# Keeping every pair's stacked queries and keys in SBUF, splitting the work of the parts over three engines, and moving the zero fill and the weights

**Profiler page.** The page is one execution under the profiler, slowest core; times in us unless marked ns, Lnnn a source line. Parts: engine busy times, 40 slices in busy tenths (PEclk is TensorE's granted clock), DMA queues, the critical chain, the costliest instruction groups (busy, mean ns, idle before and its releaser), DMA issues.

```text
span 294.2 us, 7076 instructions
## 1 busy us (share of the span) xinstructions
PE 207.6 (71%) x1953; PEld 163.2 (55%) x1953; DVE 164.8 (56%) x577; ACT 128.1 (44%) x327; POOL 128.4 (44%) x372
## 2 busy tenths in 40 slices
PE   0087632068888886988879698841079999999981
PEld 0086521045565554655556465431079999999971
DVE  6959998025557554575745558245025565646550
ACT  2057740044445444435435344412046667565640
POOL 1453441000112463574636557666232656565542
PEclk9997995555555565555555757555559999999998
DMA  6696799503635425363361631510321222222000
GB/s 175 195 334 187 175 310 307 141 2 111 109 111 99 120 41 109 110 146 111 74 141 52 132 108 40 177 39 18 101 63 37 74 58 75 63 68 64 24 7 0
DMA packets 31391, 31.68 MB, mean 108 GB/s; under 512 B 2803, under 2 KB 27252, under 8 KB 31360
## 3 DMA queue, kind: packets, MB, share of 16 engines
q1 hardware_dynamic: 29040, 26.73, 34.8%
q0 software_dynamic: 1504, 3.17, 3.5%
q10 hardware_dynamic: 816, 1.42, 1.7%
HBM read 18.61 MB, written 12.95 MB: 107 GB/s over the span
## 4 chain that ended last, share of the span: by engine, by line
PE 40%; DMA 18%; issue 12%; DVE 11%; POOL 6%; SPq 4%; ACT 3%; DVEq 2%; POOLq 1%; ACTq 1%
DMA qk<-qk_stacked 14%; PE bank L975 7%; PE bank L856 6%; PE scoresT L959 4%; PE scores L959 4%; PE scores L968 4%; SPq L369 3%; PE scores L835 3%; PE scoresT L968 3%; PE scoresT L845 3%; PE bank L864 2%; DMA qk_stacked<-parts_sb 2%; PE bank L923 2%; DVE w_sb L664 1%; PE bank L920 1%
## 5 line engine op out<-in xcount | busy, mean ns | idle before, releaser
L672 DVE TENSOR_REDUCE rowmax<-scores 128x8 f32<-128x1024 f32 x32 | 39.0, 1219 | 33.8 <-PE scores L835 33.8
L548 ACT ACTIVATE probsT<-scoresT 128x1024 f32<-128x1024 f32 x32 | 32.8, 1024 | 25.9 <-PE scoresT L845 25.8
L508 POOL DMA_INDIRECT out<-final,numbers x23 | 22.6, 984 | 31.5 <-DVE final L795 28.6
L856 PE MATMUL bank<-probsT,vpad 128*32 128x128 f32 x512 | 34.1, 415 | 1.9 <-ACT probsT L548 1.8
L554 ACT COPY maxT<-bank 24x128 bf16<-24x128 bf16 x32 | 8.2, 255 | 59.2 <-PE bank L884 59.2
L466 POOL TENSOR_TENSOR var<-mv,eps 128x1 f32<-128x1 f32 x16 | 3.1, 191 | 65.3 <-DVE mv L697 65.2
L845 PE MATMUL scoresT<-qk 51*128 51x128 bf16 x256 | 19.1, 298 | 11.1 <-DMA qk<-maxT 11.1
L835 PE MATMUL scores<-qk 48*128 48x128 bf16 x256 | 19.1, 299 | 11.1 <-DMA qk<-qk_stacked 5.6
L975 PE MATMUL bank<-w_sb,ctx_all 128*128 x184 | 25.5, 281 | 1.2 <-DVE final L795 1.2
L856 PEld LDWEIGHTS bank<-probsT,vpad 128*32 128x32 f32 x512 | 18.8, 157 | 9.8 <-issue 5.7
L975 PEld LDWEIGHTS bank<-w_sb,ctx_all 128*128 128x128 f32 x184 | 22.3, 191 | 2.4 <-issue 1.4
(11 more groups left out here) (176 smaller groups left out, 508.4 us busy)
## 6 DMA issues: line engine op xcount, KB each, us to landing
qk<-qk_stacked SPq DMA_DIRECT2D x16, 384.0 KB, 6.3
w_sb<-w SPq DMA_DIRECT2D x8, 512.0 KB, 3.5
qk_stacked<-w_sb SPq DMA_DIRECT2D x4, 768.0 KB, 7.6
qk_stacked<-parts_sb SPq DMA_DIRECT2D x4, 768.0 KB, 7.5
tile_rows<-empty SPq DMA_DIRECT2D x1, 2967.0 KB, 11.1
got<-tile_rows SPq DMA_DIRECT2D x23, 129.0 KB, 2.1
w_sb<-w SPq DMA_DIRECT2D x8, 256.0 KB, 3.8
qk<-maxT SPq DMA_DIRECT2D x64, 3.0 KB
```

The costliest lines, as they stand in the source:

```text
L508: g.indirect_dma_start(out, bass.IndirectOffsetOnAxis(numbers[k][:, :], 0), final[k][:, :], None, bounds_check=TOKENS - 1, oob_is_err=Fals ...
L548: a.activation(probsT[g][:, :, :, :].rearrange("k h j q -> k (h j q)"), scoresT[:, :, :].rearrange("k h q -> k (h q)"), ACT.Exp, scale=flo ...
L672: v.tensor_reduce(rowmax[w][:, g, :, 0, :], scores[:, :, :].rearrange("t h (j k) -> t h j k", j=QUAD), X, ALU.max).then_inc(max_ok, 1)
L856: last = t.matmul(bank[4][32 * j:32 * j + 32, f * S:(f + 1) * S], vpad[u][:, 4 * f + j, :], probsT[g][:, h, j, :], start=True, stop=True)
```

**Starting point.**

| | before |
|---|---|
| time, median of 3 runs | 295.94 us |
| span of the profiled execution | 294.2 us |
| TensorE, VectorE, ScalarE, GpSimd busy | 207.6, 164.8, 128.1, 128.4 us |
| a stack's write to memory, 768 KB, median from issue to landing | 7.5 us |
| a stack's load, 384 KB an issue, median from issue to landing | 6.3 us |
| zero fill of the tile rows, 2967 KB in one transfer | 11.1 us |
| share of the loads of stacks in the chain that ended last | 13.5% |
| granted TensorE clock, 75 to 90 us / 215 to 294 us | 0.50 / 0.95 |
| DMA, 40 to 60 us | 236 GB/s, engines 0.86 busy |

**Reference program.**

```python
x = x + attention(layernorm(x), ctx, ctx, Wq, bq, Wk, bk, Wv, bv, Wo, bo)   # softmax(q k / sqrt(8)) v
x = x + ffn(layernorm(x), ...)

def ffn(x):                                 # top1 = argmax of the router's softmax
    for i in range(8):
        a, g = split(x @ w1[i] + b1[i])
        y = (a * sigmoid(g)) @ w2[i] + b2[i]
        out = out + where(top1 == i, y, 0.0)
```

**Change tried.** One buffer `qk_all` holds the stacks of all 8 pairs. The three parts of each value are made once: ScalarE writes the high part from PSUM, VectorE subtracts it from the projection, ScalarE rounds the rest to the middle part, and GpSimd makes the low part. Where a part stands in several slots of the stack, the transfer to memory repeats it. Rows of -1 come from one small tile, by transfer. Five pairs are written and read back ahead of the first slot, the last three in slots -1, 0 and 1. The zero fill is cut into 23 transfers in slots -1 to 4, and each expert's weights are loaded in one of the slots 6 to 13. The loops are written out, the statistics of x are taken four batches at a time, and the context arrives in two transfers.

```diff
-        qk = [sb(f"qk{c}", [128, 2, HALF, 2 * S], bf16) for c in range(2)]
+        qk_all = sb("qk_all", [128, PAIRS, 2, HALF, 2 * S], bf16)
...
-            def write_parts(pair, u, half, out_sem):
-                sp.wait_ge(parts_ok, 2 * pair + 2)
-                dst = qk_dram[bass.ds(pair, 1), :, :, :, :, :].rearrange(
-                    "o q (r d) p i t -> (d p i) (o q r) t", r=SLOTS)
-                sp.dma_start(dst, parts(u, half)).then_inc(out_sem, 16)
+            def write_parts(pair):
+                sp.wait_ge(parts_ok, pair + 1)
+                for r, n, a in ((0, 3, 0), (3, 2, 1), (5, 1, 2)):
+                    to = qk_dram[pair, :, HD * r:HD * (r + n), :, :, :].rearrange("q (r d) p i t -> q (d p i) r t", d=HD)
+                    sp.dma_start(to[0], parts(pair)[:, 0, 0:n, :]).then_inc(qk_out[pair], 16)
+                    sp.dma_start(to[1], parts(pair)[:, 1, a:a + 1, :].to_broadcast([128, n, 2 * S])
+                                 ).then_inc(qk_out[pair], 16)
...
+            def load_qk(pair):
+                sp.wait_ge(qk_out[pair], 6 * 16)
                 for h in range(2):
+                    sp.dma_start(qk_all[64 * h:64 * h + ROWS, pair, :, :, :].rearrange("k q i t -> k q (i t)"),
+                                 qk_dram[pair, :, :, h, :, :].rearrange("q k i t -> k q (i t)")).then_inc(qk_in[pair], 16)
...
-            sp.dma_start(tiles_dram.rearrange("(j s) w -> s j w", s=S),
-                         empty[:, :].unsqueeze(1).to_broadcast([S, TILES, WIDTH])).then_inc(tiles_empty, 16)
-            for u in range(2):
-                write_parts(u, u, 0, first_out)
-            sp.wait_ge(first_out, 32)
-            load_qk(0, 0)
-            with sp.Fori(1, PAIRS // 2 - 1) as i:
-                for u in range(2):
-                    write_parts(2 * i + u, u, i, qk_out)
-            write_parts(PAIRS - 2, 0, PAIRS // 2 - 1, qk_out)
-            sp.wait_ge(qk_in, 32)
-            load_qk(1, 1)
-            write_parts(PAIRS - 1, 1, PAIRS // 2 - 1, qk_out)
-
-            sp.wait_ge(qk_out, 16 * (PAIRS - 2))
+            for pair in range(5):
+                write_parts(pair)
+                if pair:
+                    load_qk(pair - 1)
+            load_qk(4)
...
             def slot_fn(b, p, u, c, now, nxt, prev, prev2, route):
-                if now and u == 0 and not (isinstance(p, int) and p in (0, PAIRS - 1)):
-                    sp.wait_ge(qk_in, 32 * (p + 1))
-                    wait(sp, b_mm, 2 * b)
-                    load_qk(p + 1, 1 - c)
-                if now and u == 1:
-                    load_expert(p)
-                if isinstance(b, int) and b == B - 1:
+                if nxt:
+                    load_max(b, 0)
+                if -1 <= b <= 1:
+                    write_parts(b + 6)
+                if nxt:
+                    load_max(b, 1)
+                if -1 <= b <= 1:
+                    load_qk(b + 6)
+                if -1 <= b <= 4:
+                    for j in range(4 * (b + 1), min(4 * (b + 2), TILES)):
+                        empty_tile(j)
+                if 6 <= b < 6 + E:
+                    load_expert(b - 6)
+                if b == 6 + E:
                     sp.dma_start(b2_sb[:, :], b2.partition_broadcast(128)).then_inc(in_ffn, 16)
-                if nxt:
-                    for g in range(2):
-                        load_max(b, 1 - u, c if u == 0 else 1 - c, g)
...
+            def low(pair):
+                pool.wait_ge(mid_ok, pair + 1)
+                g.tensor_tensor(parts(pair)[:, :, 2, :], resid[pair % 2][:, :, :], parts(pair)[:, :, 1, :],
+                                ALU.subtract).then_inc(parts_ok, 1)
...
+            def high(pair):
+                u = pair % 2
+                for q, bias in ((0, bq_sb), (1, bk_sb)):
+                    act.wait_ge(P_mm, 2 * pair + q + 1)
+                    a.activation(parts(pair)[:, q, 0, :], bank[2 + 2 * q + u][:, 0:2 * S], ACT.Identity,
+                                 bias=bias[:, 0:1]).then_inc(high_ok, 1)
...
+            def mid(pair):
+                act.wait_ge(resid_ok, pair + 1)
+                a.copy(parts(pair)[:, :, 1, :], resid[pair % 2][:, :, :]).then_inc(mid_ok, 1)
...
-            def split(pair, u, half):
-                s = parts(u, half)
-
-                dve.wait_ge(high_ok, pair + 1)
-                v.tensor_copy(s[:, 1:6:2, :], high[u][:, 0:1, :].to_broadcast([128, 3, 2 * S]))
-                v.tensor_copy(s[:, 6:9, :], high[u][:, 1:2, :].to_broadcast([128, 3, 2 * S]))
-                dve.wait_ge(resid_ok, pair + 1)
-                v.tensor_copy(s[:, 0:10:9, :], resid[u][:, :, :])
-                dve.drain()
-                v.tensor_tensor(s[:, 2:12:9, :], resid[u][:, :, :], s[:, 0:10:9, :], ALU.subtract
-                                ).then_inc(parts_ok, 1)
-                v.tensor_copy(s[:, 4:11:6, :], s[:, 0:10:9, :]).then_inc(parts_ok, 1)
+            def residue(pair):
+                u = pair % 2
+                wait(dve, parts_ok, pair - 1)
+                for q, bias in ((0, bq_sb), (1, bk_sb)):
+                    dve.wait_ge(high_ok, 2 * pair + q + 1)
+                    last = v.scalar_tensor_tensor(resid[u][:, q, :], bank[2 + 2 * q + u][:, 0:2 * S], bias[:, 0:1],
+                                                  parts(pair)[:, q, 0, :], ALU.add, ALU.subtract)
+                last.then_inc(resid_ok, 1)
```

More of the change, by code:

```diff
@@ L100, in xattn_ffn, with parts @@
         rstd1 = sb("rstd1", [128, B])
-        staged = [sb(f"staged{u}", [128, 4, D]) for u in range(2)]
+        staged = [sb(f"staged{u}", [128, 2, D]) for u in range(2)]
         stagedT = [sb(f"stagedT{u}", [128, 4 * S]) for u in range(2)]
-        qkf = [sb(f"qkf{u}", [128, 2, 2 * S]) for u in range(2)]
         resid = [sb(f"resid{u}", [128, 2, 2 * S]) for u in range(2)]
[L105 to L110, removed]
-        qk = [sb(f"qk{c}", [128, 2, HALF, 2 * S], bf16) for c in range(2)]
+        minus = sb("minus", [PARTS, HALF * 2 * S], bf16)
+        def parts(pair):
+            words = 2 * PARTS * S
+            return w1_sb[:, pair * words:(pair + 1) * words].bitcast(bf16).rearrange(
+                "k (q a t) -> k q a t", q=2, a=PARTS)
+        qk_all = sb("qk_all", [128, PAIRS, 2, HALF, 2 * S], bf16)
         rowmax = [sb(f"rowmax{u}", [128, 2, 2, PARTS, QUAD]) for u in range(2)]
@@ L181, in xattn_ffn @@
         P_mm, V_mm = sem("P_mm"), sem("V_mm")
-        qkf_ok, high_ok, v_ok = sem("qkf_ok"), sem("high_ok"), sem("v_ok")
-        resid_ok, parts_ok = sem("resid_ok"), sem("parts_ok")
-        first_out, qk_out = sem("first_out"), sem("qk_out")
+        high_ok, resid_ok, mid_ok, parts_ok, v_ok = (
+            sem(n) for n in ("high_ok", "resid_ok", "mid_ok", "parts_ok", "v_ok"))
+        qk_out = [sem(f"qk_out{p}") for p in range(PAIRS)]
         step_done, places_found = sem("step_done"), sem("places_found")
-        qk_in = sem("qk_in")
+        qk_in = [sem(f"qk_in{p}") for p in range(PAIRS)]
+        minus_ok, minus_in = sem("minus_ok"), sem("minus_in")
         max_in = [sem("max_in0"), sem("max_in1")]
@@ L240, in slot, with run_slots @@
                     b % 2 == 0 and b >= 4)
[L242 to L251, removed]
+        def run_slots(slot_fn):
+            for b in range(B + 3):
                 slot(slot_fn, b)
@@ L366, in load_max @@
+            sp.wait_ge(minus_ok, 1)
+            for h in range(2):
+                sp.dma_start(qk_all[64 * h + ROWS:64 * h + DEPTH, :, 1, :, :].rearrange("k p i t -> k p (i t)"),
+                             minus[:, :].unsqueeze(1).to_broadcast([PARTS, PAIRS, HALF * 2 * S])).then_inc(minus_in, 16)
+            for pair in range(5):
[3 more added lines that the diff above has]
+            load_qk(4)
+            def load_max(b, g):
                 sp.wait_ge(maxT_ok, 2 * b + g + 3)
+                pair, w = (b + 1) // 2, (b + 1) % 2
@@ L437, in _ @@
                 g.memset(vpad[u][:, :, HD:HD + 1], 1.0)
-            rstd_of_x(1, FIRST, B)
             g.tensor_copy(ident_bf[:, :], ident[:, :]).then_inc(consts, 1)
[L443 to L448, removed]
+            def low(pair):
+                pool.wait_ge(mid_ok, pair + 1)
+                g.tensor_tensor(parts(pair)[:, :, 2, :], resid[pair % 2][:, :, :], parts(pair)[:, :, 1, :],
+                                ALU.subtract).then_inc(parts_ok, 1)
+            for pair in range(PAIRS):
+                if pair + 1 < B // FIRST:
+                    rstd_of_x(pair + 1)
+                low(pair)
             pool.wait_ge(obias_ready, 1)
@@ L455, in scatter_rows @@
                 pool.drain()
+                if q == 0:
+                    pool.wait_ge(tiles_empty, 16 * TILES)
                 for k in range(2):
@@ L524, in _, with evac_T, keep_v, front @@
             act.wait_ge(in_w, 32)
-            def evac_T(pair, u):
+            def evac_T(pair):
                 act.wait_ge(T_mm, pair + 1)
                 wait(act, V_mm, pair - 1)
```

(134 more changed lines are left out.)

44 lines of the change are left out of this document (18 added, 26 removed).

**Predicted.** It took transfers at 236 GB/s to bound the front and busy TensorE to limit the later gain: 296 - 11 (front) + 5 (first slots) - 10 (loads) - 4 (clock) = 276 us, range 261 to 292 us.

**Outcome.** New time over old: 1.0222, so slower.

The changed kernel took 302.01 us (median of 4 runs, 300.42 to 304.27) beside 296.41 us for the kernel before (4 runs): ratio 1.0222, 95% interval 1.0169 to 1.0274. It is slower, by 1.7 to 2.7%. The profiled executions spanned 294.2 and 299.7 us; their difference of 5.5 us is taken apart here.

What follows compares the result with a forecast made beforehand.

Steps and rivals of the forecast that it cites:

- a front 11 us shorter: Up to the attention slots: less VectorE work and five pairs ahead let slot 0's maxima travel near 46 us, 11 us earlier.
- first slots 5 us longer: First three slots: writes and loads of pairs 5 to 7, plus the zero fill, share the maxima's queue; 5 us lost.
- later slots 14 us shorter: Slots from 3 on: 10 us from stack loads taken off, 4 us from a higher granted clock.
- the way to a slower kernel: Maxima queue behind writes and waiting loads, three slots take about 14 us each, clock stays low; about 300 us, chance 0.11.
- five writes of 768 KB and five loads of 384 KB, 5.8 MB: Front: these transfers bound it, about 24 us at 236 GB/s, from a first pair at perhaps 19 us.
- 10 us for the loads of stacks: From slot 3 on: taking the 7.17 us load off gives some 1.7 us a pair over six pairs, TensorE being busy.
- 4 us for a higher clock: Later slots: with fewer gaps TensorE's granted clock may rise as in the tiles (0.95), counted as 4 us.
- The expert tiles: After the attention slots: the tiles, 79 us, stay as they are.

**Why the prediction failed.**

The prediction was 276 us (261 to 292, faster with a chance of 0.82); the time was 302.01 us, 5.6 us over the kernel before. The forecast was the sum of a front 11 us shorter, first slots 5 us longer, and later slots 14 us shorter.

**The main cause of the slowdown.** The first three slots became 11.7 us longer: 34.0 us from slot 0's exponentials to slot 3's instead of 22.3. Three pairs' writes, the wait for their landing, their loads and four zero fills a slot are issued by SyncE between the small transfers of maxima that every slot waits for. One such turn took 12.1 us, 4.4 us of it until the last write had landed. With the loads moved one slot later the three slots took 27.0 us and the kernel 297.61; with the zero fill put back ahead of the first write, where the DMA engines had moved 24 GB/s, 27.0 us and 296.37; with both, 24.1 us and 293.64, which is 8.4 us less than the changed kernel. The prediction had this mechanism, in the sum at 5 us and as the way to a slower kernel at 14 us a slot; it measured 11.6, 10.9 and 11.6 us a slot. The step that failed here is the size of that term, 5 us instead of 11.7. The prediction names a write, a load and the zero fill for it; the wait for the landing appears only in the way to a slower kernel, and the time of SyncE's issues not at all. A turn of 12.1 us held 4.4 us of that wait and twelve issues of bulk (some 6 us). Behind the turn stood a second limit: with the zero fill ahead, the chain went through maxima that landed in 4.1 to 5.3 us behind the bulk, once a slot, where 1.8 us had been enough before. Either edit also takes bytes out of the three slots, so the 7 us that each gave back are not divided between SyncE's order and the traffic. With the maxima of slots 0 to 2 issued by ScalarE and all the bulk left in place, slot 2 still began 20.0 us after slot 0, against 22.5 in the changed kernel and 13.4 before, so SyncE's order alone is not the cause.

**The front gained nothing.** The step that failed was "five writes of 768 KB and five loads of 384 KB, 5.8 MB". The page's row of loads has 16 issues of 384 KB for 8 pairs, so a pair's load is two issues and 768 KB, as much as its write. Five pairs are 7.9 MB, and at the 227 GB/s moved from 23.0 to 53.7 us, with the DMA engines busy 0.94 of that time, that is 35 us; from the first write at 23.2 us it ends near 58 us, and slot 0's exponentials stood at 60.6 (59.9 before). Before the change eight pairs were written and two read back ahead of slot 0: the same ten transfers of 768 KB. ScalarE had slot 0's first maxima copied soon after 46 us, when the prediction let them travel:

```profile
46.48 0.25 ACT L547 COPY maxT<-bank 24x128 bf16<-24x128 bf16 x1 [1.84 <-PE bank L900]
```

But SyncE issued them only at 53.78 us, behind the fifth pair's write, its landing and its loads, and slot 0's scores waited for them until 59.96 us. With three pairs ahead of the slots instead of five, on top of the later loads and the fill ahead, the first maxima were issued as soon as they were copied (48.0 us), slot 0 came at 51.3 us and the kernel took 286.75 us, 0.9706 times the kernel before (0.9611 to 0.9801). So what is sent for five pairs set slot 0, in part by SyncE's order: with ScalarE issuing the maxima, and five pairs ahead, slot 0 came at 55.5 us. The first pair was expected at 19 us and its write began at 23.2; this mattered less: with the transfers of the rows of -1 and GpSimd's scales of the first layernorm (rstd) out of the way its low part came 3 us earlier, and slot 0 no earlier (61.4 us).

The first pair's delay shows how a small transfer can hold a large one. The changed kernel's rest of the context, in the list of DMA issues (KB, us to landing), and the busy time late in that transfer (the stretch; its length; busy PE, PEld, DVE, ACT, POOL; granted clock; DMA share; GB/s):

```profile
ctx_all<-ctx ACTq DMA_DIRECT2D x1, 768.0 KB, 14.9
```

```profile
14.00:16.00 2.00, 0.96 (x7) 0.71 (x5) 1.37 (x4) 1.25 (x3) 0.00 (x0) 1.00 0.18 41
```

The same transfer in the kernel that issues the rows of -1 later:

```profile
ctx_all<-ctx ACTq DMA_DIRECT2D x1, 768.0 KB, 10.3
```

A share of 0.18 is about three engines of sixteen, and the rows of -1 go into three partitions in each of two transfers; the rest of the context landed at 17.46 us. The Trainium skill, "DMA: Bandwidth & Descriptors" (Why a DMA increments its semaphore by 16 and not by 1), says that the count of engines is the largest one up to 16 that divides the slowest dimension of both sides, which for three rows is three; the trace agrees, at 0.18.

**The later slots gave 6.5 us and not 14.** The prediction counted 10 us for the loads of stacks and 4 us for a higher clock. The load of a stack did leave the chain, and the granted clock rose, from 0.55 to 0.69 between 82 and 182 us; both steps were right in direction. The step that failed is the sum of the two, which has no next limit in it. In the chain GpSimd's places (where each row goes), two indirect writes and the next slot's rstd (the scale of the second layernorm) now follow one another for 9 us of a 15.5 us pair of slots. The kernel before already took 15.56 us for its last pair of slots, which waits for no load; six such pairs would have given some 9 us, an estimate from that pair alone, and not 14. With the indirect writes put behind that scale, on top of the later loads and the fill ahead, GpSimd left the chain, but the twelve slots went only from 96.2 to 94.6 us, with TensorE and VectorE at once in its place. That is the longest of four executions (282.1 to 294.7 us), so how much of the 7.5 us missing is owed to each isn't settled.

**The expert tiles** stayed as they were: 79.05 and 78.79 us, as forecast.

**What to carry to other kernels.**

Before work is moved between written-out slots, list what its issuing engine's program has there: every transfer that a slot waits for stands behind all bulk issues and landing waits ahead of it. Here a wait for a landing was better placed one slot after its write (27.0 us for three slots instead of 34.0). Bulk that nobody waits for belongs where the DMA engines are idle, as the zero fill did at 12 to 23 us. Multiply a DMA row's KB by its count before costing it, and ask ahead of the first slot only for what that slot needs.

**What the runs showed of the hardware.**

- Most issues on SyncE's queue took 0.4 to 0.5 us for bulk, some up to 1.4 us in the changed kernel, and 0.7 us for the maxima. Six issues a write, where one had been, made 48 issues of the eight writes.
- Where the maxima were put on ScalarE's queue, SyncE's three rounds of bulk still ended within 1.1 us of where they had (87.86 and 86.80 us), and the time stayed (302.7 and 302.01 us). The Trainium skill, "DMA: Bandwidth & Descriptors" (Issuing engines are not separate DMA queues), says that transfers from several issuing engines share the same DMA engines and that spreading them saves issue time only; this run agrees, as far as it goes.
- The granted clock rose in the later slots although TensorE was busy less there, 76.92 of 100 us after and 83.94 before: the same matmuls are shorter at the higher clock (those of the probabilities with v took 376 ns in the mean after and 415 before), so a lower busy share doesn't tell that TensorE waits more.
